# One load of the table set that holds Ln and Exp, ahead of a stream of softmaxes and layer norms

### What is the reference?

```python
def _layernorm(x, axis=-1, eps=1e-05):
    m = jnp.mean(x, axis=axis, keepdims=True)
    v = jnp.var(x, axis=axis, keepdims=True)
    return (x - m) / jnp.sqrt(v + eps)

# x: (16, 512, 64), adj: (512, 512)
x = _layernorm(x + _L0(x, adj))     # 3 rounds of adj @ v and a two-layer MLP with relu
x = _layernorm(x + _L1(x, adj))     # graph attention, 8 heads of 128, then one output head
x = _layernorm(x + _L2(x, adj))     # normalized adjacency @ x @ W
x = _layernorm(x + _L3(x, adj))     # graph attention with additive scores

# the attention of _L1, once per head and once for the output layer
h = x @ W
s = jnp.einsum('bnd,bmd->bnm', h, h) * graph
s = jnp.where(s == 0.0, NEG_INF, s)
a = jax.nn.softmax(s, axis=2)
return jnp.einsum('bnm,bmd->bnd', a, h) + b
```

### Which lines change?

Ahead of the stream's loop, ACT's program gets one instruction that loads the table set by the name `natural_log_exp_and_others`, and in front of it a wait that the loop already had. [...]

```diff
@@ -659,6 +659,8 @@
                 act.activation(AT_hi[:, t, :], AT[:, t, :], ACT.Copy, scale=dinv[:, t:t + 1]).then_inc(s_at2_hi, 1)
             act.wait_ge(s_hw, 16 * (1 + HEADS))
             act.wait_ge(s_u0, 3)
+            act.wait_ge(s_slope, 1)
+            act.preload_act_table_set("natural_log_exp_and_others")
             act.wait_ge(s_slope, 1)
             for g in range(STEPS_ALL):
                 j, t = divmod(g, T)
```

### What did one profiled run look like?

The page is one execution under the profiler, slowest core; times in us unless marked ns, Lnnn a source line. Parts: engine busy times, 40 slices in busy tenths (PEclk is TensorE's granted clock), DMA queues, the critical chain, the costliest instruction groups (busy, mean ns, idle before and its releaser), DMA issues.

```text
span 1540.2 us, 25584 instructions
## 1 busy us (share of the span) xinstructions
PE 1376.3 (89%) x7535; PEld 740.2 (48%) x7535; DVE 1168.0 (76%) x2611; ACT 1101.9 (72%) x2503; POOL 422.5 (27%) x1066
## 2 busy tenths in 40 slices
PE   6998689999999999999999999898989998998645
PEld 5665445445545454445444445454545454544322
DVE  3325589888889887888798888889788888886434
ACT  3213178888888887888788887888788878886543
POOL 1020033333333332333233323332333223331100
PEclk9999889999999999999999999999999999999767
DMA  8000000000000010001000100010001000010000
GB/s 155 9 1 0 0 8 22 22 15 22 15 15 16 15 36 8 15 15 35 15 15 15 33 18 8 22 29 22 8 15 35 15 15 15 17 33 8 21 9 19
DMA packets 44345, 31.29 MB, mean 20 GB/s; under 512 B 31904, under 2 KB 33440, under 8 KB 44208
## 3 DMA queue, kind: packets, MB, share of 16 engines
q1 hardware_dynamic: 42224, 28.99, 7.1%
q10 hardware_dynamic: 1984, 0.66, 0.2%
HBM read 27.24 MB, written 2.39 MB: 19 GB/s over the span
## 4 chain that ended last, share of the span: by engine, by line
PE 35%; issue 26%; POOL 10%; DVE 7%; ACT 7%; POOLq 0%; DVEq 0%; ACTq 0%
PE bank L1027 10%; PE bank L779 10%; POOL pb L537 4%; POOL pn L538 3%; PE bank L898 3%; POOL ng L542 2%; ACT pr L719 2%; DVE ex L1310 2%; ACT L645 2%; PE bank L1044 2%; DVE sc L1268 2%; PE bank L911 2%; PE bank L902 2%; PE bank L900 2%; ACT pT_all L685 1%
## 5 line engine op out<-in xcount | busy, mean ns | idle before, releaser
L719 ACT ACTIVATE pr<-ex,ng 128x512 f32<-128x512 f32 x576 | 412.1, 720 | 177.8 <-POOL ng L542 142.7
L1268 DVE CUSTOM_DVE_ANT_0 sc<-bank,A 128x512 f32<-128x512 f32 x576 | 373.5, 685 | 135.4 <-PE bank L902 113.3
L779 PE MATMUL bank<-ident,pr 128*128 128x128 f32 x2560 | 354.2, 282 | 43.7 <-ACT pT_all L685 43.7
L1310 DVE SCALAR_TENSOR_TENSOR ex<-sc 128x512 f32<-128x512 f32 x576 | 371.2, 685 | 0.0
L779 PEld LDWEIGHTS bank<-ident,pr 128*128 128x128 f32 x2560 | 282.0, 143 | 174.4 <-issue 143.3
L685 ACT COPY pT_all<-bank 128x512 f32<-128x512 f32 x640 | 339.4, 582 | 35.3 <-PE bank L779 34.8
L537 POOL TENSOR_SCALAR pb<-mx 128x2 f32<-128x2 f32 x288 | 133.7, 464 | 718.6 <-DVE mx L1268 695.8
L1027 PE MATMUL bank<-pT_all,xd 128*64 128x512 f32 x1024 | 263.4, 614 | 0.0
L898 PEld LDWEIGHTS bank<-x_st_all,hr 64*128 64x128 f32 x512 | 48.0, 184 | 219.5 <-issue 154.5
L898 PE MATMUL bank<-x_st_all,hr 64*128 64x512 f32 x512 | 128.6, 499 | 22.1 <-DVE mx L1268 21.9
L538 POOL TENSOR_SCALAR pn<-mx 128x2 f32<-128x2 f32 x288 | 138.9, 482 | 0.0
(11 more groups left out here) (176 smaller groups left out, 1699.6 us busy)
## 6 DMA issues: line engine op xcount, KB each, us to landing
hb<-rc_rows SPq DMA_DIRECT2D x128, 128.0 KB, 2.9
ed_bc<-ed_rows SPq DMA_DIRECT2D x16, 256.0 KB, 3.3
G<-in_x_dram SPq DMA_DIRECT2D x4, 512.0 KB, 9.2
X<-in_x_dram SPq DMA_DIRECT2D x4, 512.0 KB, 6.8
out_dram<-X SPq DMA_DIRECT2D x32, 64.0 KB, 2.1
A<-in_adj_dram SPq DMA_DIRECT2D x4, 256.0 KB, 4.7
rc_rows<-rrow SPq DMA_DIRECT2D x64, 4.0 KB
v_st_all<-in_L_gnn_Wh_dram ACTq DMA_DIRECT2D x4, 128.0 KB, 5.9
```

What stands on the lines that cost most here:

```text
L719: act.activation(pr[:, 2 * f + h, :], (sc if kind(j) == "L" else ex)[:, 2 * f + h, :], ACT.Exp, bias=ng2[:, f, h:h + 1], scale=GROW if kin ...
L779: return pe.transpose(to, of, ident[0:parts, 0:parts])
L1268: dve.tensor_tensor_reduce(sc[:, 2 * f + h, :], banks[h][:, :], A[:, t, :], 1.0, LOWEST, ALU.mult, ALU.max, mx2[:, f, h:h + 1]).then_inc(h ...
L1310: dve.scalar_tensor_tensor(out=ex[:, 2 * f + h, :], in0=sc[:, 2 * f + h, :], scalar=0.0, in1=sc[:, 2 * f + h, :], op0=ALU.is_equal, op1=AL ...
```

### How fast was the old version?

| | before |
|---|---|
| time, median of 3 | 1542.02 us (1541.01 to 1542.54) |
| profiled execution, its time | 1542.01 us |
| span of the profiled execution | 1540.2 us |
| PE busy | 1376.3 us (89%) |
| DVE busy | 1168.0 us (76%) |
| ACT busy | 1101.9 us (72%) |
| POOL busy | 422.5 us (27%) |
| L645 on ACT, share of the chain that ended last | 2% |
| L719 on ACT, share of the same chain | 2% |
| mean granted TensorE clock | 0.962 of full speed |

### Faster or slower?

The edit saved 3.1% of the run time.

The changed kernel took 1493.01 us (median of 4 runs, 1489.76 to 1494.55), the kernel before 1541.51 us over the runs made beside it (1535.69 to 1542.54). The ratio is 0.969, 95% interval 0.966 to 0.972: 48.5 us less, 2.0 us for each of the 24 roots. The prediction had 1511 us and a range down to 1496 us. The way was right, and the gain was half as large again as forecast.

What follows compares the result with a forecast made beforehand. The prediction took a ring of all engines, PE closest to full (1376.3 of 1540.2 us busy), to bound the stream. Taking 1.3 us for each of 24 roots, 31 us, off the kernel before, it forecast 1511 us, between 1496 and 1527 us.

Steps and rivals of the forecast that it cites:

- the call ahead of the loop makes 49 loads go: In ACT's stream: one load ahead of the loop replaces 49 loads, 61.6 us of ACT's time in all.
- a root gives back at most the 2.57 us of its two loads: At each layer-norm root: the gain is capped by its two loads and by what some engine lost; upper bound 61.6 us.
- PE's waits say how much of it is on the path: PE's 25 waits for ACT's copies of the transposes, about one for each root: up to 43.7 us can come back.
- 1.3 us for each of 24 roots: Forecast gain at the stream's roots, 31 us, with some gained time eaten where PE waits for DVE or POOL.
- the ring: All engines of the stream bound it together, PE closest to full: 1376.3 of 1540.2 us busy.
- the softmax's Exp gains from its new set: Rival at the softmax's Exp: its set makes the gain; 1493 us with one load a root, clearly below 1530 with two.
- a load costs a fixed share of its time wherever it stands: Rival for ACT's loads at the roots: 1517 us with one load a root, 1589 with four, 1541 with the root moved.

### Why the prediction missed by its size

**The main cause of the outcome** is that two table loads of 1.28 us stood in the in-order list of ACT (ScalarE) at each of 24 layer-norm roots (the logarithm and exponential that make a reciprocal root). At 19 of them PE (TensorE) was waiting for the copies right behind. Taking them away shortened ACT's list by 2.70 us a root, and PE's wait for these copies fell from 43.7 to 8.0 us. The kernel took 48.5 us less. With the loads put back by hand and nothing else changed the kernel took 1541.2 us against 1493.0 us without them. One load of `natural_log_exp_and_others` (L663, 1283 ns) served both functions for the whole stream: 24 logarithms, 24 exponentials of the roots and 640 of the softmax follow it with no other load.

**That the call ahead of the loop makes 49 loads go: right.** The stream after has none at the roots and none at the softmax's Exp, where 24, 24 and one stood, and one stands ahead of it (L663). ACT's busy time fell by 62.3 us, of which 61.6 us are these 49 loads less the new one. Why a load is put at one place and not at another no trace shows; they show where the loads stood, with the call and without it.

**That a root gives back at most the 2.57 us of its two loads: right to 0.13 us for ACT's list, wrong for the kernel at three roots.** ACT's list became 2.70 us shorter: 1.28 us for the load ahead of the exponential (3.23 to 1.95 us) and 1.42 us for the one ahead of the logarithm (1.95 to 0.53 us). The logarithm starts 0.09 us before the accumulator read ahead of it ends where no load stands between them (807.26 us against 807.17 + 0.18), and that overlap comes back too. At three roots where PE's clock had been low the kernel won 3.0 to 3.7 us (below). The gap ahead of a load added next to nothing: one began 0.02 us after the accumulator read ended (821.93 us against 821.72 + 0.19), the other 0.02 us after the logarithm (823.54 us against 823.22 + 0.30).

**That PE's waits say how much of it is on the path: right, and they should have been trusted.** The prediction read the 25 waits, 43.7 us in all, as about one for each root. In fact two of them, 1.1 us, lie ahead of the first root and stayed, 18 lie behind the first 18 roots, and one of 4.8 us behind the twentieth. The other four, 5.0 us, lie at the end of the stream. The first 18 roots lie in the full stream, and there the waits sum to 32.9 us, 1.83 us each. The same softmax Exp behind the eighteenth root began at 1394.41 us before and at 1355.23 us after, 39.2 us earlier. Without 4.1 us that belong to the clock (below) that is 35.1 us or 1.95 us a root: the waits came back whole, with some 2 us more.

Root by root the two differ: over a period of three roots without a fall of the clock, waits of 5.7 us gave back 6.05 us, but the wait of 1.75 us in it gave 1.6 us. The wait of 4.8 us, which the prediction took as not curable by the 2.57 us of two loads, shrank to 0.57 us with one of 1.17 us behind it. Part of this is that PE itself came later there, since its clock was low ahead of it.

**The step that failed is the term "1.3 us for each of 24 roots".** It took the mean wait of 1.75 us and discounted it to 1.3 us, because the gained time would be eaten by other waits of the ring in which the engines wait for each other. Measured: 2.0 us for each root, 48.5 us in place of 31. Almost nothing was eaten. PE's wait for DVE's row maxima grew by 1.1 us (25.2 to 26.3), over the whole stream, and no other wait of PE grew by more than 0.2 us. PE's idle time fell from 163.9 to 122.2 us. That DVE (76% busy) and POOL (27%) had room to follow PE fits this, but no run tested it.

The slack had already been taken off in the wait that the trace shows. With no load, one, two and four loads at a root, ACT's stretch from the accumulator read to the copies is 0.53, 1.95, 3.23 and 5.80 us, and PE's wait at the third root of a period of three (in the stream the roots come in a pattern that repeats after three) is 0, 1.08, 2.35 and 4.92 us: from one load on, the stretch less 0.88 us. That 0.88 us is the slack, and a discount for slack would subtract it a second time. At the other two roots of a period the two-load waits are 1.6 and 1.75 us and the one-load waits 0.31 and 0.48 us.

**What the prediction had no term for is PE's clock.** Behind three of the first 18 roots before, the granted clock fell to 0.50 for some 3 us. There the eight transposes behind the wait took 1.47, 1.94 and 1.83 us and not 1.1 us, and the kernel before fell back against the changed one by 3.1, 3.7 and 3.0 us, which is 1.5, 1.1 and 1.5 us more than at the roots of the same place in the period, 4.1 us together. After the change no such fall lies between 205 and 1378 us. PE's busy time fell by 8.4 us with the same matmuls, while the mean granted clock rose from 0.962 to 0.967. With four loads at a root, where 15 of 18 roots had their eight transposes at the lower clock, 61.6 us of further loads cost 87.0 us. Against the kernel with two loads put back PE's wait for the copies grew by 42.8 us there and PE's busy time by 34.6 us with the same matmuls. Why the clock falls behind one wait of 2.35 us and not behind the next of the same length isn't settled by these runs. Nor are the roots' waits the only ones: with one load a root both falls stood behind a wait of 1.26 us for DVE, which the changed kernel has five times without a fall.

**The rest lies at the end of the stream**, behind the last pair of heads, where the six last roots gave 10.9 us (50.1 less 39.2 us in the profiled executions), 1.8 us each. PE's longest wait there, for what the last but one layer norm writes, with two roots one behind the other ahead of it, fell from 11.4 to 7.7 us. How the other 7.2 us split was not isolated. By the profiled executions the count of 1.3 us a root was 18.9 us short of the 50.1 us gained: 11.7 us are the discount at the first 18 roots (35.1 us against 18 times 1.3), 4.1 us the clock behind them, 3.1 us the last six.

**The rivals fell.** That the softmax's Exp gains from its new set: with two loads a root and the new set the ratio to before was 1.0008. That a load costs a fixed share of its time wherever it stands: with the roots' 48 loads kept and only moved to where ACT was idle, the kernel took 1512.4 us and not 1541.2 us, and one load a root cost 16.4 us, the second 31.7 us.

### What carries over to other kernels?

Here a rarely used function on an engine busy for 72% of the span was paid at its place in that engine's list, not by the engine's busy share: the roots with their 48 loads behind a step's Exp made the kernel 1541.2 us, ahead of it 1512.4 us. So look for the instruction right behind it and for who waits on that. Where the fullest engine has a wait put down to that place, and about as many of them as there are such functions, count the waits whole: slack is already taken off in them, here 0.88 us at the third root of a period. The whole 43.7 us would have given 1498 us, against 1493.0 us measured and 1511 us with the discount. That it comes so near is in part luck: 8.0 us of these waits stayed, and time that came back elsewhere, the clock's among it, made up for them. When a load can't be removed, move it in front of a wait that its engine has anyway; with all 48 loads of the roots kept and only moved so, the kernel took 1512.4 us, 28.7 of the 48.5 us.

### What did the runs show of the hardware?

- A wait of 2.34 us on PE was followed by some 3 us at a granted clock of 0.50, in which eight 128x128 transposes took 1.94 us and not 1.1 us. In the kernel before such a fall came behind three of 18 roots (waits of 1.75, 2.34 and 1.76 us; the 18 waits were 1.19 to 2.35 us). With the same two loads a root put back by hand four falls came behind waits at other roots, from 440.4, 665.7, 809.1 and 1147.0 us, and one, from 641.8 us, ahead of a root. With four loads a root it came behind 15 of 18 (waits of 2.7 to 4.9 us). With one load a root it came twice behind a wait of 1.26 us and one of 0.33 us.
- A table load on ACT took 1283 ns in every group of every run here, and needless loads of the set that is already in place took the same 1283 ns: with one such load ahead of each logarithm, the 24 of them were 30.8 us.
- A load right behind another began without a gap: with four loads a root, three of 1.283 us started at 832.22, 833.51 and 834.80 us.
- A load ahead of the logarithm lengthened ACT's list by 1.42 us (0.53 to 1.95 us) and a second one ahead of the exponential by 1.28 us (1.95 to 3.23 us), though each took 1283 ns.
